# A new order of jobs and nine slots for probabilities in a fused attention and expert layer

**Profiler page.** The page is one execution under the profiler, slowest core; times in us unless marked ns, Lnnn a source line. Parts: engine busy times, 40 slices in busy tenths (PEclk is TensorE's granted clock), DMA queues, the critical chain, the costliest instruction groups (busy, mean ns, idle before and its releaser), DMA issues.

```text
span 129.6 us, 3001 instructions; the slowest of 8 cores (128.1 to 129.6 us)
## 1 busy us (share of the span) xinstructions
PE 122.1 (94%) x1151; PEld 61.3 (47%) x1151; DVE 103.2 (80%) x154; ACT 94.8 (73%) x185; POOL 68.3 (53%) x106
## 2 busy tenths in 40 slices
PE   5978999989989999999999999999999999999991
PEld 1326859547656756333323333333433233347990
DVE  5068979699999899999999899889979982255272
ACT  4016885874647755999999999999899999991000
POOL 8300319899199588788789168059949411000000
PEclk9999999999999999999999999999999999999999
DMA  3899996740008998001001001012010010013002
GB/s 61 164 386 344 296 331 238 253 93 21 3 8 263 228 206 347 17 0 46 0 0 40 5 0 40 0 46 80 1 46 2 0 40 5 0 47 98 13 9 81
DMA packets 9741, 12.49 MB, mean 96 GB/s; under 512 B 1136, under 2 KB 7040, under 8 KB 9472
## 3 DMA queue, kind: packets, MB, share of 16 engines
q1 hardware_dynamic: 9584, 12.24, 31.5%
q10 hardware_dynamic: 144, 0.07, 0.3%
HBM read 9.41 MB, written 2.89 MB: 95 GB/s over the span
## 4 chain that ended last, share of the span: by engine, by line
PE 73%; DVE 14%; DMA 5%; ACT 4%; issue 1%; ACTq 1%; DVEq 0%
PE psum L949 23%; PE psum L922 14%; DVE unit_max L724 12%; PE psum L896 10%; PE psum L972 6%; PE psum L934 5%; DMA res<-x 5%; PE psum L821 3%; PE psum L849 2%; ACT probs L577 2%; PE psum L906 2%; PE psum L786 2%; PE psum L808 1%; PE psum L796 1%; PE psum L840 1%
## 5 line engine op out<-in xcount | busy, mean ns | idle before, releaser
L724 DVE TENSOR_REDUCE unit_max<-psum 128x2 f32<-128x1024 f32 (+1 forms) x74 | 75.3, 1073 | 4.6 <-PE psum L896 3.9
L577 ACT ACTIVATE probs<-psum 128x512 f32<-128x512 f32 (+1 forms) x119 | 65.6, 643 | 2.3 <-PE psum L922 2.1
L949 PE MATMUL psum<-probs,v_aug 128*32 128x256 f32 x512 | 37.2, 388 | 0.1
L896 PE MATMUL psum<-k_stack,q_stack 51*128 51x512 bf16 x128 | 25.2, 380 | 0.6 <-ACT gu L544 0.6
L922 PE MATMUL psum<-q_stack,k_stack 51*128 51x512 bf16 x128 | 24.6, 384 | 0.5 <-DVE unit_max L724 0.4
L949 PEld LDWEIGHTS psum<-probs,v_aug 128*32 128x32 f32 x512 | 11.9, 108 | 17.2 <-ACT probs L577 6.5
L922 PEld LDWEIGHTS psum<-q_stack,k_stack 51*128 51x128 bf16 x128 | 6.4, 93 | 19.3 <-ACT probs L577 8.5
L896 PEld LDWEIGHTS psum<-k_stack,q_stack 51*128 51x128 bf16 x128 | 7.8, 93 | 9.9 <-issue 3.4
L417 POOL CAST neg_parts<-neg_max 128x8 bf16<-128x8 f32 x8 | 1.7, 218 | 20.2 <-DVE neg_max L731 20.2
L543 ACT ACTIVATE gate<-psum 128x256 f32<-128x256 f32 x10 | 3.8, 383 | 9.4 <-PE psum L934 8.1
L934 PE MATMUL psum<-x_high,w_gu_high 128*128 128x256 f32 x32 | 9.7, 304 | 0.7 <-ACT gu L544 0.6
(11 more groups left out here) (105 smaller groups left out, 153.5 us busy)
## 6 DMA issues: line engine op xcount, KB each, us to landing
gu<-wgu SPq DMA_DIRECT2D x10, 256.0 KB, 9.1
w_dn<-wdn SPq DMA_DIRECT2D x1, 1280.0 KB, 8.7
res<-x SPq DMA_DIRECT2D x4, 256.0 KB, 6.7
xn<-weights_by_expert SPq DMA_DIRECT2D x1, 1024.0 KB, 5.6
heads_out<-heads SPq DMA_DIRECT2D x8, 128.0 KB, 1.7
q_stack<-q_stacks SPq DMA_DIRECT2D x6, 96.0 KB, 4.1
k_stack<-k_stacks SPq DMA_DIRECT2D x12, 48.0 KB, 3.9
spread_all<-spread SPq DMA_DIRECT2D x1, 384.5 KB, 8.0
```

The costliest lines, as they stand in the source:

```text
L577: act.activation(probs[:, i % PSLOTS, part * BLK:(part + n) * BLK], psum[:, bank:bank + n, :].rearrange("p b n -> p (b n)"), ACT.Exp, scal ...
L724: nc.vector.tensor_reduce(unit_max[:, g % 2, a * OT + qt, part:part + n, kh], psum[:, bank:bank + n, :], AX.X, ALU.max).then_inc(max_done, 1)
L896: last = nc.tensor.matmul(pb((PLACE["max", m] + e) % RING), q_stack[rows, p, t, a, qt * P:(qt + 1) * P], k_stack[rows, p, kh * BLK:(kh + 1 ...
L949: last = nc.tensor.matmul(pb(COLLECT)[h * VW:(h + 1) * VW, 0:OWN], v_aug[:, v // 2 * 2 + e, kt, :], probs[:, i % PSLOTS, h * OWN:(h + 1) * ...
```

**Starting point.**

| | us |
|---|---|
| time, median of three runs | 131.82 (130.69 to 132.95) |
| the profiled execution's own time | 131.51 |
| its span on the slowest core | 129.6 |
| TensorE busy, share of the span | 122.1, 94% |
| VectorE busy | 103.2, 80% |
| ScalarE busy | 94.8, 73% |
| GpSimd busy | 68.3, 53% |

**Task.**

```python
xn = layernorm(x)                                  # (2, 1024, 256)
Q, K, V = xn @ Wq.T, xn @ Wk.T, xn @ Wv.T          # 32 heads, 8 key/value heads, D = 8
Q, K = rope(Q), rope(K)
probs = softmax(Q @ K.T / sqrt(8))                 # each key/value head serves 4 query heads
attn = (probs @ V) @ Wo.T
shared = (silu(xn @ sg) * (xn @ su)) @ sd          # hidden 256
combine = top2(softmax(xn @ router))               # 8 experts, hidden 128
routed = sum_e combine[e] * ((silu(xn @ wg[e]) * (xn @ wu[e])) @ wd[e])
out = x + attn + shared + routed
```

**Modification.**

`PSLOTS`, the number of slots for probabilities, goes from six to nine, so that an exponential waits for the values job nine scores earlier. The list of jobs is another one. It holds the same jobs; three M jobs stand ahead of the first F job, F7 to F9 stand later, values jobs may lag up to eight scores behind, and more scores stand early.

```diff
-PSLOTS = 6
+PSLOTS = 9
 ORDER = """
-F1 M0 M1 R1 M2 M3 M4 F2 M5 F3 M6 M7 F4 C0 M8 M9 F5 M10 T0 M11 M12 S0 F6 M13 M14 S1 F7 M15 S2 M16 F8 M17 S3
-M18 V0 V1 V2 M19 S4 M20 F9 M21 S5 M22 V3 T1 S6 M23 V4 S7 M24 V5 S8 M25 V6 S9 M26 V7 T2 S10 M27 V8 S11 M28
-S12 M29 V9 S13 S14 M30 V10 V11 S15 M31 V12 S16 M32 V13 S17 M33 S18 V14 M34 V15 S19 M35 T3 S20 M36 V16 S21
-M37 V17 S22 S23 M38 V18 V19 S24 M39 V20 S25 M40 V21 S26 M41 V22 S27 M42 V23 T4 S28 M43 V24 S29 M44 V25 S30
-M45 V26 S31 M46 S32 V27 V28 S33 M47 S34 V29 V30 V31 M48 S35 S36 V32 M49 S37 M50 V33 S38 M51 V34 T5 M52 S39
-M53 V35 V36 S40 M54 S41 V37 V38 V39 S42 M55 S43 V40 V41 M56 S44 V42 S45 M57 S46 V43 M58 T6 S47 M59 V44 S48
-M60 V45 S49 M61 V46 S50 M62 V47 S51 M63 S52 S53 V48 V49 V50 S54 T7 S55 V51 S56 V52 S57 S58 V53 V54 S59 V55
-S60 S61 V56 S62 V57 V58 S63 V59 V60 V61 V62 V63
+M0 M1 M2 F1 M3 R1 F2 M4 M5 F3 M6 M7 M8 F4 F5 C0 M9 M10 T0 F6 M11 S0 M12 S1 S2 M13 V0 S3 M14 V1 S4 M15 V2 S5 M16
+V3 S6 M17 V4 T1 S7 M18 V5 S8 M19 V6 S9 M20 V7 M21 S10 S11 F7 M22 S12 M23 V8 V9 S13 M24 F8 M25 S14 M26 V10 T2 S15
+M27 V11 S16 M28 V12 S17 M29 V13 S18 M30 V14 V15 M31 S19 M32 F9 M33 S20 M34 V16 T3 S21 M35 V17 S22 M36 V18 S23
+M37 S24 V19 M38 V20 S25 M39 V21 S26 M40 V22 S27 M41 V23 S28 M42 T4 V24 S29 M43 V25 S30 M44 V26 S31 M45 V27 S32
+M46 S33 M47 V28 S34 M48 V29 S35 M49 V30 S36 M50 V31 T5 S37 M51 V32 S38 M52 V33 S39 M53 V34 S40 M54 S41 V35 V36
+S42 M55 S43 V37 M56 V38 V39 S44 M57 S45 V40 V41 M58 S46 T6 M59 S47 M60 V42 S48 M61 V43 S49 S50 M62 V44 V45 S51
+M63 S52 V46 V47 S53 S54 S55 V48 T7 V49 V50 S56 S57 V51 V52 S58 S59 V53 V54 V55 S60 S61 V56 V57 S62 S63 V58 V59
+V60 V61 V62 V63
 """
```

**Effect.** The kernel now needs 2.5% more time.

| | before | after |
|---|---|---|
| time, median, us | 131.88 | 135.41 |
| ratio to before, 95% interval | | 1.0248 [1.0203, 1.0292] |
| profiled execution's own time, us | 131.51 | 134.90 |
| its span, us | 129.6 | 132.9 |
| TensorE busy, us | 122.1 | 121.9 |

A forecast was written before the change was run, and what follows sets the result against it. VectorE and ScalarE were taken to share the limit from 26 to 117 us. Regaining 2.0 us, half of VectorE's 4.0 us of waiting, gave 131.8 - 2.0 = 129.8 us, range 127.6 to 132.2.

The forecast's parts named there:

- early exponentials fill ScalarE's idle time: Between 40 and 60 us, scores moved ahead let exponentials fill ScalarE's idle 3.2 us, then 1.0 us of the next ten.
- the end comes forward only as far as the last maximum does: After the last maxima job, M63, twelve scores remain as before, so relieving ScalarE alone shortens nothing.
- VectorE regains half of its 4.0 us of waiting: From 26 to 117 us, VectorE's waits, nearly all for maxima matmuls, total about 4.0 us; 2.0 us expected back.
- The sum: Whole kernel: 131.8 us less 2.0 us of VectorE's waiting gives 129.8 us.
- reductions of half a pair: VectorE's maxima: 20 halves of 682 ns beside 51 whole reductions of 1218 ns; split pairs stay about as frequent.
- S10 moves ahead from behind M27: Early in the job list, score S10 was said to follow M21 instead of M27; no separate time given.
- The strongest way to the other side: Late F7 to F9, about 1 us of ScalarE copies each, push the end back 3 us; over 2% slower: chance 0.10.
- three more slots let values wait: In TensorE's stream, three more slots let it hold values back while feeding both other engines; no separate size given.

**Why the prediction was wrong.**

The measured cause, outright: F9 now stands behind M32, and GpSimd, whose own list puts the ninth block ahead of the split of the fourth head's maxima, holds turn T3 back until F9 is done. TensorE idles 2.6 us, and on seven of the eight cores its clock is halved behind that, for nearly seven microseconds on the slowest core and about half as long on the six others. With the ninth block's work moved behind the split on GpSimd, and nothing else altered, the changed kernel took 131.14 us, 0.9% less than the kernel before, instead of 135.41 us.

- *Forecast: 129.8 us, that is 2.0 us faster, range 127.6 to 132.2 us.* Measured 135.41 us, 2.5% slower (interval 2.0 to 2.9%): the wrong direction.
- *Forecast: early exponentials fill ScalarE's idle time.* They did: ScalarE was busy 9.60 us of the ten between 40 and 50 us, against 6.83 before.
- *Forecast: the end comes forward only as far as the last maximum does.* The link is right, and it also worked the other way: from its first maximum to its last a core took 3.0 us longer by the median (83.4 against 80.4 us), and the median span of a core grew by as much (131.7 against 128.75 us).
- *Forecast: VectorE regains half of its 4.0 us of waiting.* This is the step that failed. Its idle time ahead of maxima rose to 8.7 us. The sum took the order to move work between TensorE, VectorE and ScalarE alone, and had no term for GpSimd, which follows a list of its own between the maxima of one head and its turn. Nor was the half regained without that wait: with GpSimd's list altered the idle time was 3.7 us. A core then took 1.0 us less from its first maximum to its last (79.4 against 80.4 us), and the kernel gained 0.9%, about 1.2 us of the forecast 2.0 us. Part of that is 16 reductions of half a pair instead of 20, which the forecast had left as frequent; the rest is not shown. On the way there VectorE also lost 1.07 us behind F7, which now stands in the third head.
- *Forecast: S10 moves ahead from behind M27.* This was misread. In the old list it stood behind M26, so it moved by one M job less; nothing of the sum hangs on it.
- *The strongest way to the other side: F7 to F9 on a ScalarE without slack, 134.8 us.* The time is near the measured one, and that is luck: the reason isn't the measured one. ScalarE was busy only 5.81 us between 60 and 70 us, so it was starved, and with F7 to F9 left late but GpSimd's list altered the loss was gone. For the old order the rival has something: with F9 alone moved late and GpSimd's wait taken away, 1.4% stayed lost, though as a wait of VectorE for maxima matmuls behind F9 (1.32 us).
- *Forecast: three more slots let values wait.* Nine slots in the old order gave a ratio of 1.0054 [1.0003, 1.0105] and left the stretch from first to last maximum at 80.4 us, so the slots are worth nothing without an order that uses them. What they are worth in the new order was not run.
- *Not in the forecast: the clock.* The rows of before show 1.00 throughout, and the prediction took it as given. With TensorE's hole filled by eleven idle matmuls the kernel took 133.74 us, ratio 1.0145; from there to 1.0248 is the price of the half clock, 1.0% or about 1.4 us. The other 2.4%, about 3.1 us, is the hole, counted from the 0.9906 without it. The intervals of 1.0145 and 1.0248 overlap, but the traces agree with the split: from first to last maximum a core took 79.4 us without the hole, 82.1 us with it filled, and 83.4 us with it left open (six cores). The one core that kept its clock beside an open hole took 82.1 us.

The Trainium skill, "TensorE: Matmul & The Clock Gate", section "Part 1: The HAM clock gate (the "warmup" mystery)", says that the clock passes either half or all of its pulses, and that an idle TensorE falls back to half. The traces agree: 1.00 ahead of the hole, 0.50 from 70 to 74 us. Its section "Architectural detail: the array is 16× 32×32, not 1× 128×128" says that each of GpSimd's own cores takes its queue strictly in order. The trace agrees: it has the maxima ready at 64.45 us and their split at 68.13 us, behind the ninth block.

That the wait for GpSimd starts the loss, and that the clock falls for the idle time, is shown by two runs: the one with GpSimd's list altered, in which both are gone, and the one with the hole filled, in which the wait stays and the clock doesn't fall. Why one core (core 3, span 129.5 us, clock 0.998) kept its clock after the same 2.6 us stays open.

**What to carry to other kernels.**

Before a job is moved in a shared order, follow its result through every engine's list, above all that of the engine which looks idle: GpSimd was busy 53% of the span, and a job of it whose result TensorE takes only at about 120 us stood ahead of one that all needed at once. Where several engines feed one in-order TensorE, put the short step that releases it ahead of bulk work in the same list; here that edit alone turned a loss of 2.5% into a gain of 0.9%. And price a hole in TensorE with its sequel: 2.6 us idle cost about 3.1 us of the kernel's time (2.7 us by the cores' traces), and the halved clock behind it about 1.4 us more. Where a program's cores start at different times, measure each from a point of its own: two "slowest cores" that started 1.45 us apart made the new order look 0.6 us ahead where by the median it was 0.4 us behind.

**What the runs showed of the hardware.**

Short gaps were enough for a fall of the clock, but did not always bring one. With 2.6 us idle in the middle of the work 44 of 48 records of cores had a mean clock under 0.99. In the run with F9 behind M26, two waits of 0.7 us came on all eight cores of the profiled execution and ahead of a fall on four; 18 of 40 records were under 0.99. With F9 late in the old order it was 10 of 32, and the fall came behind waits of 0.74 and 0.53 us on two of eight cores. Filled with multiplications of constants, the gap of 2.6 us left 1 of 32. With no such gap in the new order it was 6 of 80, and in the kernel before 7 of 152, and 5 of 56 on the chip on which the run with F9 behind M26 was made; where those fell isn't recorded. One that is recorded, in the nine-slot run, came behind 2.83 us of waiting near 8 to 10 us, at the kernel's start; in the run with the hole filled a core waited 2.58 us there and kept its clock.

What a fall cost is steadier than where it came: 1.3 to 1.5 us of a core's stretch of maxima (82.1 to 83.4, 82.3 to 83.8, 82.8 to 84.2 or 84.3 and 81.2 to 82.7 us), and 2.7 to 2.8 us where the mean clock was 0.974 and not 0.987 (84.8 and 84.0 us). A values job of eight matmuls took 0.64 us at full clock and 1.08 us at half.
